# Last stage of a decoder kernel: three elementwise steps move from VectorE to ScalarE, and VectorE's order of work changes

### Which function is being tuned?

```
x = x + (ctx @ W_O + b_O)
h = _layernorm(x)              # (x - m) / sqrt(v + 1e-5), over the last axis

def _L1_ffn_ref(x, weight):
    w_scale = jnp.mean(jnp.abs(weight)) + 1e-08
    w_quant = clip(round(weight / w_scale), -1.0, 1.0)
    a_scale = jnp.max(jnp.abs(x), axis=-1, keepdims=True) + 1e-08
    a_quant = round(clip(x / a_scale * 127.0, -128.0, 127.0))
    y = jnp.einsum('bsi,oi->bso', a_quant, w_quant)
    return y * (w_scale * a_scale / 127.0)
x = x + _L1_ffn_ref(h, L1_ffn_weight)
```

### Which lines change?

The normalisation `(x - mean) * rstd` on VectorE goes. ScalarE computes `dev = x - mean` (four activations with a bias), ahead by one batch; VectorE takes the largest magnitude of `dev` and multiplies it by rstd; ScalarE multiplies `dev` by `by = rstd / a` (four activations with a scale); VectorE multiplies by 127, adds the rounding constant and clamps, both in float32; ScalarE takes the constant away and writes bf16 (one activation of 128x1024). On VectorE the sums and statistics of batch b+1 (`front`) move from behind the update of batch b-1 to the head of iteration b. TensorE's order is unchanged.

```diff
--- before.py
+++ after.py
@@ -1836,12 +1836,14 @@
         ident16, ones = ph.sb("ident16", [P, P], BF16), ph.sb("ones", [P, P])
         wsum, wscale, winv = ph.sb("wsum", [P, 1]), ph.sb("wscale", [P, 1]), ph.sb("winv", [P, 1])
         norm = Norm(ph, "ln", EPS_X)
-        xn, q = ph.two("xn", [P, TB, D]), ph.two("q", [P, TB, D])
+        dev, q = ph.two("dev", [P, TB, D]), ph.two("q", [P, TB, D])
         a, inv, factor = ph.two("a", [P, TB]), ph.two("inv", [P, TB]), ph.two("factor", [P, TB])
+        minus_mean, big, by = ph.two("minus_mean", [P, TB]), ph.two("big", [P, TB]), ph.two("by", [P, TB])
+        minus_round = ph.sb("minus_round", [P, 1])
         qi, qT = ph.two("qi", [P, TB, D], BF16), ph.two("qT", [P, KC, N], BF16)
         s_w, s_c, s_ws, s_wp = ph.sem("weights"), ph.sem("constants"), ph.sem("weight_steps"), ph.sem("weight_sum")
-        s_xn, s_a, s_ae, s_inv, s_fac, s_q = (ph.pair(x) for x in ("xn", "amax", "amax_eps", "inverse", "factor", "quant_steps"))
-        s_round = ph.pair("rounded")
+        s_mm, s_dev, s_a, s_ae, s_inv, s_fac = (ph.pair(x) for x in ("minus_mean", "deviation", "amax", "amax_eps", "inverse", "factor"))
+        s_big, s_by, s_q, s_added, s_round = (ph.pair(x) for x in ("largest", "scale", "quantity", "round_added", "rounded"))
         s_qi, s_t, s_qT, s_y, s_x, s_st = (ph.pair(x) for x in ("quantised", "turned", "qT", "product", "x_updated", "stored"))
         WSTEPS = 7
         with nc.Block() as block:
@@ -1859,6 +1861,7 @@
             def _(pool):
                 ph.clear_others(pool)
                 nc.gpsimd.memset(ones[:, :], 1.0).then_inc(s_c, 1)
+                nc.gpsimd.memset(minus_round[:, :], -ROUND).then_inc(s_c, 1)
                 nc.gpsimd.tensor_copy(ident16[:, :], k.ident[:, :]).then_inc(s_c, 1)
                 pool.wait_ge(attn_out.s_w, attn_out.w_all)
                 for par in ALLX:
@@ -1874,7 +1877,7 @@
             @block.tensor
             def _(pe):
                 attn_out.turn(pe, 0, 0)
-                pe.wait_ge(s_c, 2)
+                pe.wait_ge(s_c, 3)
 
                 pe.wait_ge(s_ws, 1)
                 nc.tensor.matmul(y_bank[0][:, 0:1], ones[:, :], wsum[:, :], start=True, stop=True).then_inc(s_wp, 1)
@@ -1905,15 +1908,33 @@
 
             @block.scalar
             def _(act):
+                def deviations(b, it, par):
+                    act.wait_ge(s_mm[par], it + 1)
+                    act.wait_ge(s_q[par], it * TB)
+                    for i in range(TB):
+                        xi = k.x[:, ds(b * TB + i, 1), :].rearrange("p a d -> p (a d)")
+                        nc.scalar.activation(dev[par][:, i, :], xi, ACT.Identity, bias=minus_mean[par][:, i:i + 1]).then_inc(s_dev[par], 1)
+
                 def store(b, it, par):
                     act.wait_ge(s_x[par], it * TB + TB)
                     act.dma_start(result[ds(b, 1)].rearrange("b (i p) d -> p (b i) d", p=P), k.x[:, ds(b * TB, TB), :]).then_inc(s_st[par], 16)
 
                 for par in ALLX:
                     attn_out.copies(act, 0, par)
+                act.wait_ge(s_c, 3)
+                deviations(0, 0, 0)
                 for it, par, b, first, left in pipelined(act):
+                    act.wait_ge(s_by[par], it + 1)
+                    act.wait_ge(s_round[par], it)
+                    for i in range(TB):
+                        nc.scalar.activation(q[par][:, i, :], dev[par][:, i, :], ACT.Copy, scale=by[par][:, i:i + 1]).then_inc(s_q[par], 1)
                     if left == 2:
                         attn_out.copies(act, it + 1, par)
+                    if left:
+                        deviations(b + 1, *after(it, par))
+                    act.wait_ge(s_round[par], it + 1)
+                    act.wait_ge(s_t[par], it)
+                    nc.scalar.activation(qi[par][:, :, :], q[par][:, :, :], ACT.Identity, bias=minus_round[:, :]).then_inc(s_qi[par], 1)
                     if not first:
                         store(b - 1, *prior(it, par))
                     act.wait_ge(s_t[par], it + 1)
@@ -1953,34 +1974,37 @@
                                                        scalar=factor[par][:, i:i + 1], in1=xi, op0=ALU.mult, op1=ALU.add).then_inc(s_x[par], 1)
 
                 src = lambda b: (lambda i: k.x[:, ds(b * TB + i, 1), :].rearrange("p a d -> p (a d)"))
-                attn_out.sums(dve, 0, 0, 0)
-                wait_apart(ph, dve, attn_out.s_x[0], TB)
-                norm.statistics(dve, 0, 0, src(0))
+
+                def front(b, it, par):
+                    attn_out.sums(dve, b, it, par)
+                    wait_apart(ph, dve, attn_out.s_x[par], it * TB + TB)
+                    norm.statistics(dve, par, it, src(b))
+
+                    dve.wait_ge(s_dev[par], it * TB)
+                    nc.vector.tensor_scalar(minus_mean[par][:, :], norm.mv[par][:, :, 0], -1.0, None, ALU.mult).then_inc(s_mm[par], 1)
+                front(0, 0, 0)
                 for it, par, b, first, left in pipelined(dve):
-                    norm.apply(dve, par, it, src(b), lambda i: xn[par][:, i, :], s_xn[par])
-                    dve.wait_ge(s_xn[par], it * TB + TB)
-                    nc.vector.tensor_reduce(a[par][:, :], xn[par][:, :, :], AX.X, ALU.max, apply_absolute_value=True).then_inc(s_a[par], 1)
+                    if left:
+                        front(b + 1, *after(it, par))
+                    dve.wait_ge(s_dev[par], it * TB + TB)
+                    nc.vector.tensor_reduce(big[par][:, :], dev[par][:, :, :], AX.X, ALU.max, apply_absolute_value=True).then_inc(s_big[par], 1)
+                    dve.wait_ge(s_big[par], it + 1)
+                    dve.wait_ge(norm.s_rstd[par], it + 1)
+                    nc.vector.tensor_tensor(a[par][:, :], big[par][:, :], norm.rstd[par][:, :], ALU.mult).then_inc(s_a[par], 1)
                     dve.wait_ge(s_a[par], it + 1)
                     nc.vector.tensor_scalar_add(a[par][:, :], a[par][:, :], 1e-8).then_inc(s_ae[par], 1)
                     dve.wait_ge(s_ae[par], it + 1)
                     nc.vector.reciprocal(inv[par][:, :], a[par][:, :]).then_inc(s_inv[par], 1)
                     nc.vector.tensor_scalar(factor[par][:, :], a[par][:, :], wscale[:, :], None, ALU.mult).then_inc(s_fac[par], 1)
                     dve.wait_ge(s_inv[par], it + 1)
-                    for i in range(TB):
-                        nc.vector.tensor_scalar(q[par][:, i, :], xn[par][:, i, :], inv[par][:, i:i + 1], 127.0, ALU.mult, ALU.mult).then_inc(s_q[par], 1)
-
-                    dve.wait_ge(s_q[par], it * TB + TB)
-                    nc.vector.tensor_scalar(q[par][:, :, :], q[par][:, :, :], ROUND, ROUND + 127.0, ALU.add, ALU.min).then_inc(s_round[par], 1)
+                    dve.wait_ge(s_q[par], it * TB)
+                    nc.vector.tensor_tensor(by[par][:, :], inv[par][:, :], norm.rstd[par][:, :], ALU.mult).then_inc(s_by[par], 1)
                     if not first:
                         update(*prior(it, par), b - 1)
-                    if left:
-                        nit, npar = after(it, par)
-                        attn_out.sums(dve, b + 1, nit, npar)
-                        wait_apart(ph, dve, attn_out.s_x[npar], nit * TB + TB)
-                        norm.statistics(dve, npar, nit, src(b + 1))
-                    dve.wait_ge(s_round[par], it + 1)
-                    dve.wait_ge(s_t[par], it)
-                    nc.vector.tensor_scalar(qi[par][:, :, :], q[par][:, :, :], ROUND, -128.0, ALU.subtract, ALU.max).then_inc(s_qi[par], 1)
+                    dve.wait_ge(s_q[par], it * TB + TB)
+                    nc.vector.tensor_scalar(q[par][:, :, :], q[par][:, :, :], 127.0, ROUND, ALU.mult, ALU.add).then_inc(s_added[par], 1)
+                    dve.wait_ge(s_added[par], it + 1)
+                    nc.vector.tensor_scalar(q[par][:, :, :], q[par][:, :, :], ROUND + 127.0, ROUND - 128.0, ALU.min, ALU.max).then_inc(s_round[par], 1)
                 update(B // 2 - 1, 1, B - 1)
```

### Where does the old version spend its time?

One profiled execution on the slowest core, in us unless ns is written; L12 is line 12 of the kernel. 1 busy time (PEld: TensorE's weight loads), 2 busy tenths in 40 slices (PEclk: granted clock), 3 DMA queues, 4 the chain that ended last, 5 costly groups with the idle time before them and its releaser, 6 DMA issues. The chain is left out here.

```text
span 2854.5 us, 43894 instructions
## 1 busy us (share of the span) xinstructions
PE 2372.0 (83%) x12790; PEld 1253.3 (44%) x12839; DVE 1596.0 (56%) x4403; ACT 1288.2 (45%) x1996; POOL 641.1 (22%) x509
## 2 busy tenths in 40 slices
PE   6948989979389999997719998589969589999965
PEld 3413444456223333333619997356646222222233
DVE  6756767535377776771600000446635478878657
ACT  4714556626326665564103332123316347767721
POOL 4530101003421111211340000454433300000022
PEclk9968999989669999998859999699989779999977
DMA  3475766256945544521655554200005865555122
GB/s 132 159 151 80 120 107 95 54 171 207 203 70 84 89 75 75 80 41 49 212 168 191 177 179 145 66 23 0 0 28 194 203 84 86 101 84 87 34 69 66
DMA packets 254898, 302.46 MB, mean 106 GB/s; under 512 B 19600, under 2 KB 217744, under 8 KB 254608
## 3 DMA queue, kind: packets, MB, share of 16 engines
q1 hardware_dynamic: 211488, 223.33, 36.4%
q10 hardware_dynamic: 40176, 68.82, 8.3%
q0 software_dynamic: 3072, 8.39, 0.9%
HBM read 200.86 MB, written 98.44 MB: 105 GB/s over the span
## 5 line engine op out<-in xcount | busy, mean ns | idle before, releaser
L909 ACT ACTIVATE core_probs<-core_t 128x1024 f32<-128x1024 f32 (+3 forms) x768 | 680.6, 912 | 429.7 <-PE core_t L832 187.0
L785 PE MATMUL core_s<-core_ks,core_qs 96*128 96x512 bf16 (+3 forms) x1536 | 531.5, 383 | 180.3 <-DMA core_ks<-qk_split 87.1
L829 PE MATMUL core_t<-core_qs,core_ks 99*128 99x512 bf16 (+3 forms) x1536 | 479.8, 359 | 12.9 <-ACT core_probs L909 7.4
L986 DVE CUSTOM_DVE_ANT_0 core_scratch<-core_s,core_add_q 128x512 f32<-128x512 f32 x512 | 342.6, 690 | 168.3 <-PE core_s L785 134.5
L785 PEld LDWEIGHTS core_s<-core_ks,core_qs 96*128 96x128 bf16 x1536 | 128.3, 98 | 671.4 <-DVE core_rowmax L989 223.2
L989 DVE TENSOR_REDUCE core_rowmax<-core_s 128x1 f32<-128x512 f32 x512 | 334.7, 688 | 84.3 <-PE core_s L785 80.2
L816 PE MATMUL core_o<-core_probs,core_vs 128*32 128x512 f32 (+3 forms) x3072 | 371.5, 556 | 0.7 <-ACT core_probs L909 0.7
L986 DVE CUSTOM_DVE_ANT_0 core_scratch<-core_s,core_ahead_q 128x128 f32<-128x128 f32 (+3 forms) x512 | 235.0, 489 | 115.1 <-PE core_s L785 105.2
L747 POOL TENSOR_TENSOR core_negrest<-core_negmax,core_negpart 8x512 f32<-8x512 f32 x48 | 55.2, 1150 | 1047.8 <-ACT core_negpart L926 1047.8
L829 PEld LDWEIGHTS core_t<-core_qs,core_ks 99*128 99x128 bf16 x1536 | 150.0, 99 | 145.1 <-ACT core_probs L909 40.5
L1568 DVE TENSOR_TENSOR moe_y<-moe_bank,moe_b 128x256 f32<-128x256 f32 x39 | 16.6, 425 | 323.7 <-PE moe_bank L1509 323.7
(11 more groups left out here) (230 smaller groups left out, 3342.2 us busy)
## 6 DMA issues: line engine op xcount, KB each, us to landing
moe_w1t<-in_moe_w ACTq DMA_DIRECT2D x39, 1024.0 KB, 4.9
qk_split<-proj_parts SPq DMA_DIRECT2D x96, 384.0 KB, 2.7
core_qs<-qk_split SPq DMA_DIRECT2D x288, 128.0 KB, 4.7
core_ks<-qk_split SPq DMA_DIRECT2D x252, 128.0 KB, 7.6
v_heads<-proj_v SPq DMA_DIRECT2D x24, 1024.0 KB, 5.0
core_vs<-v_heads SPq DMA_DIRECT2D x24, 1024.0 KB, 10.9
attn_out<-core_attn SPq DMA_DIRECT2D x24, 512.0 KB, 3.4
proj_cx<-in_ctx ACTq DMA_DIRECT2D x16, 512.0 KB, 4.5
```

What stands on the lines that cost most here:

```text
L785: nc.tensor.matmul(s_bank[u % 2][:, 0:n], qs[par][0:SROWS, h, i * P:(i + 1) * P], ks[par][0:SROWS, h, 0:n], start=True, stop=True).then_in ...
L829: last = nc.tensor.matmul(out, ks[par][0:MROWS, h, kt * P:(kt + 1) * P], qs[par][0:MROWS, h, c0:N], start=True, stop=not masked)
L909: nc.scalar.activation(probs[s % 2][:, 2 * pair:2 * pair + 2, c0:N], t_bank[pair][:, :, c0:N], ACT.Exp, scale=scale).then_inc(s_exp[pair], 1)
L986: nc.vector.tensor_tensor_reduce(out=scratch[u % 2][:, 0:n], in0=s_bank[u % 2][:, 0:n], in1=add, scale=1.0, scalar=-3.0e38, op0=ALU.add, o ...
```

### How fast was the old version?

| | |
|---|---|
| time, median of 3 runs | 2855.84 us (2854.1 to 2857.52) |
| the profiled execution's own time | 2856.29 us |
| span of its profile | 2854.5 us |
| busy share over the span: TensorE, VectorE, ScalarE, GpSimd | 83%, 56%, 45%, 22% |
| last phase, first projection product to the end of the span | 2738.4 to 2854.5 us |
| granted TensorE clock, mean of the span | 0.902 |

### What was predicted before the run?

VectorE set the last stage's 13.29 us batch; the change makes it a serial loop of 18.4 us. Six iterations at 5.1 us (30.6) plus about 1.4 for conversion and tail give +32 us: 2888 us, range 2880 to 2896.

### Did it help?

Change in run time: +1.5%.

The changed kernel takes 2898.07 us (median of 4 runs, 2897.74 to 2900.41) against 2854.97 us for the kernel before in the same session: ratio 1.0151, 95% interval 1.0134 to 1.0169. It is 43 us slower. The prediction had the direction and the mechanism, but gave 2888 us with a range up to 2896: the time is 2 us outside of it, and the rise a third larger than forecast.

The account below looks back on a forecast made before the run.

Parts of the forecast that it names:

- the new order of VectorE: Last stage: sums of batch b+1 open VectorE's iteration, wait for products behind batch b-1's conversion and transposes; loop becomes serial.
- the size of the serial loop: Last stage, per batch: 1.1 us conversion, 9.1 on TensorE and ScalarE, 8.7 less 0.7 on VectorE; 18.4 us with hand-overs.
- From the transposes to the end of the projection products: Last stage, TensorE: start of transposes to end of products takes 9.0 us, VectorE idle but for two sums (0.7 us).
- VectorE from the end of the products to the end of the rounding: Last stage, VectorE's serial part per batch: its 8.7 us of work less 0.7 us for the first two sums.
- three new ones: VectorE, last stage: three small operations come back per batch, about 0.5 us.
- VectorE's busy time per batch: Last stage: VectorE's own work falls from 11.77 us to about 8.7 us per batch.
- From the rounding to the transposes: Last stage: conversion on ScalarE takes 1.1 us with its hand-over.
- the scaling hides behind the update: Last stage: scaling on ScalarE is covered by VectorE's update; no size given.
- the loop cost: Last stage: six iterations (b = 1 to 6) pay 5.1 us each, 30.6 us.
- the start of the phase: Last stage, beyond the six iterations: slower conversion and serial tail add about 1.4 us.
- The strongest case for the other side: Last stage: products of b+1 ready when VectorE reaches them; seven batches 3.3 us less, 2833 us; faster given 0.03.
- TensorE's own sequence: Last stage, in the other side's case: about 10 us, it or VectorE's 8.7 us sets the batch.

### Why was the prediction right on the mechanism and too small in size?

**What was predicted.** That VectorE would lose 4 us of work and 1.06 us of waiting per batch, and get 0.5 us of small operations back, but that its new order would make a serial loop: it begins an iteration with the sums of batch b+1, whose projection products TensorE issues only behind the transposes and products of batch b-1, which need the conversion behind the rounding that ends VectorE's iteration b-1. About 18.4 us per batch instead of 13.3, +32 us in all, 2888 us.

**The main cause is as predicted: the new order of VectorE, which makes the loop serial.** In the kernel after the change VectorE idles 9.45 us and 0.91 us per batch for the projection products, where it had practically no such wait before (0.2 us over six batches). With the new order alone, all arithmetic left on VectorE, the kernel took 2900.4 us (ratio 1.0155, against 1.0151 for the whole change). With the whole change kept and TensorE's products issued one batch earlier, ahead of its wait for the quantised tile (and ScalarE's copies that feed them moved along), the wait all but vanished (0.7 us in 80), a batch took 10.5 us instead of 20.6, and the kernel took 2842.9 us, 0.44% under the kernel before. With VectorE's sums put back behind its update it took 2872.4 us: there the update overlapped the products, while the rounding still stood behind the sums.

**The moved work is not free either.** That last kernel has VectorE's old order and the three steps on ScalarE, and was still 15 us slower than the kernel before, measured beside it. In the kernel before, VectorE came to the sums just as the projection products ended, 9.0 us behind the transposes, and the next transposes followed 4.3 us later: there was little slack. With the steps on ScalarE those 4.3 us became 6.4. Inside the serial loop the move bought almost nothing: a batch took 20.6 us with it and 21.1 without, as 1.8 us less on VectorE met 2.1 us more between its last step and the transposes, and products 0.9 us shorter made the difference.

**The step that failed is the size of the serial loop: 18.4 us per batch were forecast, 20.6 measured in the middle of the phase, 20.0 over six batches (119.84 / 6).** Its terms:

- *From the transposes to the end of the projection products*, forecast 9.0: measured 8.7 (2778.64 to 2782.54 + 4.78). Right.
- *VectorE from the end of the products to the end of the rounding*, forecast 8.0: measured 9.7 (2787.32 to 2797.02). Of the 1.7 us more, 1.2 are this: the reduction is followed by five operations of 128x4, three of them old (0.17 to 0.20 us each) and two new (three new ones were put at 0.5 us in all), 0.8 us together. They took 2.0 us (2791.81 to 2793.83), since GpSimd's bias additions, which used to run beside the normalisation, now run beside them. With those additions left out they took 0.8 us. VectorE's busy time per batch thus fell by 2.2 us (11.77 to 9.55), where 3.5 had been forecast. Of the other 0.5 us, 0.24 are the hand-over from the products to the last two sums and 0.20 a wait for the scaling.
- *From the rounding to the transposes*, forecast 1.1: measured 2.2 (2797.02 to 2799.22). The conversion takes 1.14 us, as estimated, but stands in ScalarE's order behind four scalings, two copies and four deviations (together 4.2 us, 2793.86 to 2798.02), so it starts 1.0 us late. The prediction asked only whether the scaling hides behind the update, and never laid ScalarE's queue from the scale to the conversion beside VectorE's 3.2 us.

These 1.2 and 1.0 us make up the difference between 18.4 and 20.6; what else was off by a few tenths cancels. Over the six batches, the last two of which lack the bias additions, and the last ScalarE's copies too, the loop cost 41.5 us and not 30.6; the start of the phase added 3.1 us and its end 0.5, where 1.4 were forecast for both. Of the 3.1, 1.1 lie in the first sixteen products (6.52 us instead of 5.38); the rest was not traced.

**Removing either term brought back less than its size.** Each was expected to give back 6 us, to 2892 us. With the deviations moved behind the conversion the 1.0 us gap closed, and the kernel took 2897.7 us; without the later bias additions the small operations shrank, and it took 2895.3 us. Their ratios to the kernel before, 1.0137 (1.0120 to 1.0154) and 1.0126 (1.0107 to 1.0146), against the change's 1.0151 (1.0134 to 1.0169), are too wide to tell no gain from 6 us. In the one trace of each, the six batches took 118.7 and 117.1 us instead of 119.8: 1.2 and 2.8 us came back. A part of the first gain was lost on ScalarE (the bf16 copies queue behind the deviations, 0.35 us). The rest of both went into TensorE's products, whose length went with its granted clock.

In the serial loop TensorE idles 11 us per batch, is granted 0.50 (1.2 GHz of 2.4) when it resumes, and gets full clock only in the middle of the projection products. They took 4.15 to 5.8 us in the serial kernels (4.13 to 5.66 in the same six batches of the kernel before), the less the earlier in them the rise fell, and 3.7 us in the kernel that issues them a batch earlier. With the deviations behind the conversion they took 5.28 us where the change as made had 4.78, and the batch stayed at 20.5 us; what put the rise later is not shown. Where two batches of the changed kernel had products of the same length (4.70 us), the one without additions beside the small operations was 1.2 us shorter (19.27 instead of 20.49), so there the term came back whole. The Trainium skill, "TensorE: Matmul & The Clock Gate", section "HAM oscillation — how this bites in real kernels", describes such a loop, there with waits for DMA: each wait throttles the engine, and each burst begins cold; this trace agrees (0.50 at the start of the burst, 1.00 in its second half). So a term of a serial chain that can be read from two traces is not always given back when it is cut.

**The strongest case for the other side** was that the products would be ready in time, with 2833 us. It was ruled out by TensorE's program order, rightly; with that order altered the kernel took 2842.9 us, and a batch 10.5 us. That is near the 10 us that had been put down for TensorE's own sequence, but by coincidence: TensorE was busy for 6.3 us of that batch and VectorE for 9.85, so VectorE set it.

### What carries over to other kernels?

Work that is taken off the busiest engine brings nothing if the new order puts that engine's first step behind another engine's last one: before moving a step to the head of an iteration, follow its operand back through every engine's program order, and ask which iteration's end it waits for. Here the move paid (2842.9 us) only once the producer was issued a batch earlier as well. What the earlier issue alone would give the kernel before, no run shows; with VectorE busy there for 11.8 us per batch, it is unlikely to come down to 10.5. When a loop has become serial, every engine's queue and every shared resource on it must be laid out in time, for what used to hide behind the busy engine is now on the path.

### What did the runs show of the hardware?

Small VectorE operations take longer beside GpSimd's additions. In the changed kernel GpSimd's four 128x256 additions start at 2791.66, 2792.34, 2793.02 and 2793.70:

```profile
2791.66 2.77 POOL L1086 TENSOR_TENSOR x_res<-x_res,bit_bias_out 128x256 f32 x4
```

The 128x4 multiplication with two SBUF inputs (0.58 us instead of 0.16), the addition of a constant (0.65 instead of 0.17) and the scaling (0.55 instead of 0.20) end at 2792.39, 2793.08 and 2793.76, each about 0.05 us behind the start of GpSimd's next addition. The reciprocal (0.18) is not lengthened, nor is a 128x1024 reduction that ran beside the additions in the kernel with VectorE's old order (1.22 us). With the additions left out all five small operations took 0.16 to 0.20 us. The Trainium skill, "GPSIMD Engine Reference", section "Key points", has the two engines share their SBUF interfaces, with contention for VectorE instructions in a two-port mode or with two SBUF inputs. The multiplication with two SBUF inputs agrees; in which mode the other two ran, no run here shows.

The normalisation that the change removed had paid the same price. In the kernel before, its four 128x256 operations took 2.87 us beside the additions and 1.38 in the batches that have none:

```profile
2799.66 2.87 DVE L208 TENSOR_SCALAR bit_xn<-x_res,bit_ln_mean_var,bit_ln_rstd 128x256 f32 x4 [1.05 <-POOL bit_ln_rstd L202]
...
2826.08 1.38 DVE L208 TENSOR_SCALAR bit_xn<-x_res,bit_ln_mean_var,bit_ln_rstd 128x256 f32<-128x256 f32 x4 [0.91 <-POOL bit_ln_rstd L202]
```

So 1.5 us of the 2.86 taken off VectorE were not its own work but the cost of the additions beside it, and 1.2 us of such a cost came back on the small operations.

A change of the granted clock can absorb a saving. Where a serial loop lets it fall to 0.50 at every batch, sixteen 128x256 float32 products took 4.15 to 5.8 us, and a cut of 1.0 us ahead of them left the batch at 20.5 us; in the kernel that issues them a batch earlier they took 3.7 us, with the clock at 1.00 while they ran.
